# Casting late weights from step -1 on, and keeping all output weights on chip for the last eight output pieces

### What is the reference?

```python
xn = _layernorm(x)                       # x (8, 4096, 1024)
# recurrent branch s
xz = einsum('bld,ed->ble', xn, in_proj_w)          # 2048 channels
x_, z = split(xz); x_ = silu(dwconv(x_)); z = silu(dwconv(z))
dtr, Bm, Cm = split(x_proj(x_), [64, 16, 16])
delta = softplus(dt_proj(dtr) + dt_proj_b)
h = exp(delta * A) * h + (delta * x_) * B_t        # scan over l, 16 states a channel
y = sum_n(h * C_t) + D * x_
s = concat(y, z) @ out_proj_w.T
# expert branch g: 8 experts, top 2, and a shared one; width 512
expert_out = sum_k gate_k * (gelu(xn @ W1[e_k] + b1) @ W2[e_k] + b2)
shared = gelu(xn @ Ws1 + bs1) @ Ws2 + bs2
g = silu(expert_out + shared)
return x + s * g
```

### Which lines change?

The late pieces are cast in steps -1 to 8, eight a step, and the first waits for the early casts. For output pieces 8 to 15 all four quarters of the output weights are loaded once, in step 59, into four buffers (two of them the experts' w1 and w2, one their input xst); rows of the experts for these pieces move to other buffers. Output stores count on four semaphores instead of two. The identity and the convolution taps are loaded first, on the SP queue, and only they are waited for where nothing else is needed; the exponential of A moves to step -8.

```diff
--- before.py
+++ after.py
@@ -41,7 +41,7 @@
 
 LATE = [(w, e, h) for e in range(8) for w in ("w1", "w2") for h in range(4)] \
     + [("wout", q, h) for q in range(4) for h in range(4)]
-LATE_AT = dict(zip(range(-8, 12), [range(k, k + 4) for k in range(0, len(LATE), 4)]))
+LATE_AT = {s: range(8 * s + 8, 8 * s + 16) for s in range(-1, 9)}
 
 POST = {}
 
@@ -261,7 +261,9 @@
             return sb["ov_b"][:, :].bitcast(F32) if p % 2 else sb["ov_a"][:, :]
 
         def expert_rows(p, tb, k):
-            return (sb["w1"] if p >= 8 and tb else sb["ys3"])[:, k * 1024:(k + 1) * 1024]
+            if p >= 8 and tb:
+                return (sb["xsr"][:, 0:1024], sb["xsr"][:, 1024:2048], sb["hT"][:, 0:1024])[k]
+            return sb["ys3"][:, k * 1024:(k + 1) * 1024]
 
         def early_stage(k):
             return sb[("Bb", "Cb")[k % 4 // 2]][:, (k % 2) * 4096:(k % 2 + 1) * 4096].bitcast(F32)
@@ -314,7 +316,9 @@
         src = {"win": ap["w_in"], "wout": ap["w_out"], "w1": ap["w_w1"], "w2": ap["w_w2"]}
 
         def out_weights(p, q):
-            return sb["w2"][:, :] if p >= 8 and q % 2 else sb["wo"][:, :]
+            if p >= 8:
+                return sb[("wo", "w1", "w2", "xst")[q]][:, :]
+            return sb["wo"][:, :]
 
         def xc_slot(k):
             return sb["xc"][:, (k % NXC) * T:(k % NXC + 1) * T]
@@ -401,21 +405,24 @@
                     "p (k t) -> p k t", k=8),
                     in_=dr["yz"][h * 8:(h + 1) * 8, :, p * 256:(p + 1) * 256].rearrange(
                         "k p t -> p k t")).then_inc(*up16("yz", p, h))
-            if p <= 8:
+            if p < 8:
                 sp_wout(sp, p, 0)
 
         def sp_wout(sp, p, q):
-            if p >= 8 and q % 2:
-                sp.wait_ge(*(at("so", p, 1) if q == 3 else at("so", p - 1, 3) if p > 8 else
-                             at("w2", len(JOBS) - 1, 1)))
-            elif p >= 8:
-                sp.wait_ge(*(at("so", p, 0) if q else at("so", p - 1, 2 if p > 8 else 3)))
-            elif q:
+            if q:
                 sp.wait_ge(*at("so", p, q - 1))
             elif p == 0:
                 wait_late(sp, len(LATE))
-            sp.dma_start(out=out_weights(p, q), in_=dr["wout"][q, :, :]
-                         ).then_inc(*up16("wo%d" % (p >= 8 and q % 2), p, q))
+            sp.dma_start(out=out_weights(p, q), in_=dr["wout"][q, :, :]).then_inc(*up16("wo", p, q))
+
+        def sp_wout_all(sp):
+
+            sp.wait_ge(*at("so", 7, 3))
+            sp.wait_ge(*at("w1", len(JOBS) - 1))
+            for q in range(4):
+                if q == 2:
+                    sp.wait_ge(*at("w2", len(JOBS) - 1, 1))
+                sp.dma_start(out=out_weights(8, q), in_=dr["wout"][q, :, :]).then_inc(*up16("wr", q))
 
         def sp_ysh(sp, p, tb):
             t = 2 * p + tb
@@ -424,7 +431,7 @@
             if p > 8:
                 sp.wait_ge(*at("gm", p - 1, tb))
             elif p == 8 and tb:
-                sp.wait_ge(*at("w1", len(JOBS) - 1))
+                sp.wait_ge(*at("w2", len(JOBS) - 1, 1))
             elif t:
                 sp.wait_ge(*at("gm", (t - 1) // 2, (t - 1) % 2))
             sp.dma_start(out=expert_rows(p, tb, 2), in_=dr["ysh"][t * 128:(t + 1) * 128, :]
@@ -432,9 +439,9 @@
 
         def sp_out(sp, p, tb):
             t = 2 * p + tb
-            sp.wait_ge(*at("xa%d" % tb, p))
+            sp.wait_ge(*at("xa%d" % (p % 2 * 2 + tb), p))
             sp.dma_start(out=ap["out"][t * 128:(t + 1) * 128, :],
-                         in_=gated(p)[:, tb * 1024:(tb + 1) * 1024]).then_inc(*up16("st%d" % tb, p))
+                         in_=gated(p)[:, tb * 1024:(tb + 1) * 1024]).then_inc(*up16("st%d" % (p % 2 * 2 + tb), p))
 
         def sp_early(sp, k):
             if k >= 4:
@@ -550,7 +557,7 @@
                 sp_post_first(sp, 0)
                 sp_ysh(sp, 0, 0)
             if s == 59:
-                sp_wout(sp, 8, 1)
+                sp_wout_all(sp)
             for w in range(4):
                 for piece in POST.get(window_before(*window_before(s, w)), ()):
                     if piece[0] == "s" and piece[2] == 3:
@@ -573,20 +580,18 @@
                             sp_post_first(sp, p + 1)
                         if p < 8 and q < 3:
                             sp_wout(sp, p, q + 1)
-                        elif p >= 8 and q < 2:
-                            sp_wout(sp, p, q + 2)
-                        elif 8 <= p < 15:
-                            sp_wout(sp, p + 1, q - 2)
 
         def program_sp(sp):
+            sp.dma_start(out=sb["ident"][:, :], in_=ap["c_ident"]).then_inc(*up16("const1", "ident"))
+            sp.dma_start(out=sb["cv"][:, :], in_=ap["w_cv"]).then_inc(*up16("const1", "cv"))
             for t in range(6):
                 sp_x_rows(sp, t)
             for k in range(4):
                 sp_early(sp, k)
             for s in range(FIRST + 1, END + 1):
                 sp_step(sp, s)
-            for tb in range(2):
-                sp.wait_ge(*at("st%d" % tb, 15))
+            for k in range(4):
+                sp.wait_ge(*at("st%d" % k, 14 + k // 2))
 
 
         last = {"B0": ("init",), "B1": ("init",), "B2": ("init",), "B3": ("init",),
@@ -841,7 +846,7 @@
                 pr = pe_pair(pe, "sm", p, q)
                 if q == 0:
                     pe.wait_ge(*at("yz", p, 1))
-                pe.wait_ge(*at("wo%d" % (p >= 8 and q % 2), p, q))
+                pe.wait_ge(*(at("wr", 3) if p >= 8 else at("wo", p, q)))
                 wo = out_weights(p, q)
                 for tb in range(2):
                     for kc in range(16):
@@ -900,7 +905,7 @@
                         pe_block_ids(pe, LN_AT[s - 4] // 8)
 
         def program_pe(pe):
-            pe.wait_ge(*at("const", "iota"))
+            pe.wait_ge(*at("const1", "cv"))
             for s in range(FIRST, END):
                 pe_step(pe, s)
 
@@ -1063,7 +1068,7 @@
         def act_post_silu(act, p, tb):
             act.wait_ge(*at("gm", p, tb))
             if p >= 2:
-                act.wait_ge(*at("st%d" % tb, p - 2))
+                act.wait_ge(*at("st%d" % (p % 2 * 2 + tb), p - 2))
             elif p:
                 for k in range(4):
                     act.wait_ge(*at("xns%d" % k, 28 + k))
@@ -1127,12 +1132,13 @@
 
         def program_act(act):
             for nm, where in (("dtb", "w_dtb"), ("A_neg", "w_alog"), ("rs", "w_rs"),
-                              ("ident", "c_ident"), ("tri", "c_tri"), ("ones", "c_ones"),
-                              ("tab", "c_tab"), ("cv", "w_cv"), ("iota", "c_iota")):
+                              ("tri", "c_tri"), ("ones", "c_ones"), ("tab", "c_tab"),
+                              ("iota", "c_iota")):
                 act.dma_start(out=sb[nm][:, :], in_=ap[where]).then_inc(*up16("const", nm))
-            act.wait_ge(*at("const", "iota"))
-            act.activation(sb["A_neg"][:, :], sb["A_neg"][:, :], AF.Exp).then_inc(*up("A_pos"))
             for s in range(FIRST - 1, END):
+                if s == -8:
+                    act.wait_ge(*at("const", "iota"))
+                    act.activation(sb["A_neg"][:, :], sb["A_neg"][:, :], AF.Exp).then_inc(*up("A_pos"))
                 act_step(act, s)
 
 
@@ -1217,7 +1223,7 @@
         def dve_taps(dve, b):
 
             if b == 0:
-                dve.wait_ge(*at("const", "iota"))
+                dve.wait_ge(*at("const1", "cv"))
             for k in range(32):
                 op = dve.tensor_scalar(
                     sb["dA"][:, b * 2048 + k * 64:b * 2048 + (k + 1) * 64].bitcast(BF16),
@@ -1496,7 +1502,7 @@
             dve.memset(sb["cnt"][:, :], 0.0).then_inc(*up("ms", 0))
             dve.wait_ge(*at("ms", 0))
             for s in range(FIRST, END + 1):
-                if s == -8:
+                if s == -7:
                     dve.wait_ge(*at("A_pos"))
                     dve.tensor_scalar(sb["A_neg"][:, :], sb["A_neg"][:, :], -1.0, None, ALU.mult
                                       ).then_inc(*up("A_neg"))
@@ -1591,7 +1597,8 @@
             if p > 8:
                 gp.wait_ge(*at("gm", p - 1, tb))
             elif p == 8 and tb:
-                gp.wait_ge(*at("w1", len(JOBS) - 1))
+                for h in range(2):
+                    gp.wait_ge(*at("tX", len(JOBS) - 1, h))
             elif t:
                 gp.wait_ge(*at("gm", (t - 1) // 2, (t - 1) % 2))
             else:
@@ -1617,7 +1624,7 @@
             t = 2 * p + tb
             gp.wait_ge(*at("sm", p, 3))
             gp.dma_start(out=gated(p)[:, tb * 1024:(tb + 1) * 1024], in_=ap["x"][t * 128:(t + 1) * 128, :],
-                         accum_op=ALU.add).then_inc(*up16("xa%d" % tb, p))
+                         accum_op=ALU.add).then_inc(*up16("xa%d" % (p % 2 * 2 + tb), p))
 
         def gp_late_load(gp, k):
             gp.dma_start(out=sb["wo"][:, (k % 2) * 2048:(k % 2 + 1) * 2048].bitcast(F32), in_=late_piece(src, k)
@@ -1627,6 +1634,7 @@
 
             if k == 0:
                 gp.wait_ge(*at("b1d", 2))
```

(5 more changed lines are left out.)

### Where does the old version spend its time?

One profiled execution on the slowest core, in us unless ns is written; L12 is line 12 of the kernel. 1 busy time (PEld: TensorE's weight loads), 2 busy tenths in 40 slices (PEclk: granted clock), 3 DMA queues, 4 the chain that ended last, 5 costly groups with the idle time before them and its releaser, 6 DMA issues.

```text
span 2761.7 us, 35615 instructions; the slowest of 8 cores (2703.2 to 2761.7 us)
## 1 busy us (share of the span) xinstructions
PE 1780.2 (64%) x10204; PEld 930.0 (34%) x10204; DVE 2079.5 (75%) x1738; ACT 1551.2 (56%) x2353; POOL 1214.0 (44%) x899
## 2 busy tenths in 40 slices
PE   1353555555666677766776887788667886647665
PEld 1121222222332333333332443444333443324344
DVE  5412989897999899989998887688767887758710
ACT  2133555545665778768877676576656765734300
POOL 1333323223375466556623555356543563243521
PEclk9776787777888999989998898899988998967788
DMA  8989565557752544465464467665766758637777
GB/s 254 268 251 275 171 182 151 163 140 220 217 176 95 199 165 133 158 187 161 148 214 126 151 210 223 204 212 185 231 199 206 224 170 240 182 110 227 221 228 231
DMA packets 241831, 532.35 MB, mean 193 GB/s; under 512 B 23280, under 2 KB 130843, under 8 KB 220908
## 3 DMA queue, kind: packets, MB, share of 16 engines
q1 hardware_dynamic: 189820, 311.77, 36.3%
q0 software_dynamic: 50528, 217.91, 27.4%
q10 hardware_dynamic: 1296, 0.41, 0.1%
HBM read 418.13 MB, written 112.49 MB: 192 GB/s over the span
## 4 chain that ended last, share of the span: by engine, by line
PE 28%; DVE 20%; ACT 18%; issue 15%; DMA 13%; SPq 3%; POOL 1%; ACTq 1%; DVEq 1%; POOLq 0%
DVE P L1160 11%; PE B L597 9%; PE PB L597 9%; PE PA L597 9%; ACT dA L919 5%; DMA wo<-d_wout 3%; ACT L973 2%; DVE P L1168 2%; DMA Cb<-d_bc 2%; ACT L1031 2%; DMA w<-d_wout 2%; ACT xst L1022 1%; DVE bnst L1192 1%; ACT zt L973 1%; ACT L919 1%
## 5 line engine op out<-in xcount | busy, mean ns | idle before, releaser
L1160 DVE TENSOR_TENSOR_SCAN P<-dA,P 128x2057 bf16<-128x2057 f32 x256 | 1142.2, 4462 | 59.6 <-ACT dA L919 59.0
L919 ACT ACTIVATE dA<-delta,A_neg 128x512 f32<-128x512 f32 x1024 | 654.6, 716 | 13.7 <-DVE P L1160 12.9
L1539 POOL COPY cz<-P 128x8 bf16<-128x8 bf16 x112 | 129.5, 1156 | 720.9 <-DVE P L1160 720.9
L597 PE MATMUL B<-P,ident 128*128 128x512 bf16 x1024 | 313.0, 435 | 155.3 <-DVE P L1168 152.3
L1517 POOL DMA_INDIRECT w<-d_w,widx x92 | 322.0, 3500 | 166.4 <-PE PB L597 88.9
L1149 DVE TENSOR_TENSOR P<-u,Bb 128x2048 bf16<-128x2048 bf16 x256 | 309.9, 1210 | 39.7 <-DMA Bb<-d_bc 39.7
L1168 DVE TENSOR_TENSOR P<-P,Cb 128x2048 bf16<-128x2048 bf16 x256 | 314.7, 1229 | 5.8 <-DMA Cb<-d_bc 5.7
L950 ACT ACTIVATE xzh<-B 128x512 bf16<-128x512 f32 x128 | 75.5, 590 | 391.0 <-PE B L597 391.0
L597 PE MATMUL B<-xnt,win 128*128 128x512 bf16 x960 | 271.7, 433 | 11.9 <-ACT xpr L988 10.9
L597 PEld LDWEIGHTS B<-P,ident 128*128 128x128 bf16 x1024 | 101.5, 108 | 302.5 <-issue 237.5
L1176 DVE SCALAR_TENSOR_TENSOR delta<-B,dtb,spl 128x512 f32<-128x512 f32 x64 | 48.0, 750 | 199.6 <-ACT spl L937 192.7
(11 more groups left out here) (219 smaller groups left out, 3054.7 us busy)
## 6 DMA issues: line engine op xcount, KB each, us to landing
wo<-d_wout SPq DMA_DIRECT2D x48, 1024.0 KB
wo<-w_w POOLq DMA_DIRECT2D x64, 512.0 KB
win<-d_win SPq DMA_DIRECT2D x120, 256.0 KB
d_ys<-yo SPq DMA_DIRECT2D x92, 256.0 KB
d_w<-ys POOLq DMA_DIRECT2D x64, 256.0 KB
Bb<-d_bc SPq DMA_DIRECT2D x32, 512.0 KB, 10.6
Cb<-d_bc SPq DMA_DIRECT2D x32, 512.0 KB
ov_c<-d_yz SPq DMA_DIRECT2D x32, 512.0 KB
```

The costliest lines, as they stand in the source:

```text
L597: return pe.matmul(out, lhsT, rhs, start=first, stop=end, skip_group_check=True)
L919: op = act.activation(sb["dA"][:, (Q % 3) * QW + n * SEG + 2:(Q % 3) * QW + (n + 1) * SEG], sb["delta"][:, (s % 2) * T:(s % 2 + 1) * T], A ...
L1160: dve.tensor_tensor_scan(P, sb["dA"][:, (Q % 3) * QW:(Q % 3) * QW + QN], P, 0.0, ALU.mult, ALU.add).then_inc(*up("sc", Q))
L1539: gp.tensor_copy(view(sb["cz"], Q % 32 * 10 + 1, [[10, 2], [2, 4]]), view(sb["P"], (Q % 4) * QW + SEG, [[QW, 2], [SEG, 4]])).then_inc(*up( ...
```

### How fast was the old version?

| | us |
|---|---|
| median of 3 runs | 2770.97 (2748.21 to 2785.12) |
| the profiled execution's own time | 2763.29 |
| its span (core 6, the slowest) | 2761.7 |
| spans of the 8 cores | 2703.2 to 2761.7 |
| busy: TensorE | 1780.2 (64%) |
| busy: VectorE | 2079.5 (75%) |
| busy: ScalarE | 1551.2 (56%) |
| busy: GpSimd | 1214.0 (44%) |
| moved by DMA | 532.35 MB, mean 193 GB/s |

### What was predicted before the run?

The prediction took data transfer to bound the front, nearly full DMA engines in steps 0 to 8, and TensorE to remain at the end: 2771 - 60 + 20 - 35, about 2695 us, range 2645 to 2750.

### Did it help?

New time over old: 0.9689, so faster.

The changed kernel takes 2670.5 us (median of 4 runs, 2662.4 to 2690.1) against 2762.0 us before (median of 4, 2748.2 to 2785.1): ratio 0.9689, interval 0.9642 to 0.9736.

The account below looks back on a forecast made before the run.

Parts of the forecast that it names:

- The front: Up to the first scan, about 260 us: 28 late pieces (21.5 MB, about 80 us of transfer) leave; 60 us less.
- The constants: In the front: ScalarE's 27.4 us wait for the last constant ends, counted within the front's 60 us.
- Steps 0 to 9: Steps 0 to 8, eight late pieces each instead of four: slower loads, 2 us a step, 20 us more in all.
- The end: Steps 59 to the end: keeping output weights removes 28 MB and TensorE's waits; 45 us less, net 35 us.
- the one load of 4 MB ahead of output piece 8: At the end, ahead of output piece 8: this load holds TensorE about 10 us.
- The way in which it could have been slower: Steps 0 to 8 each grow by 15 us, front gains only 40: about 2830 us; slower overall given 0.04.

### Why was the prediction right, and where its reasons were not?

The forecast was 2695 us (2645 to 2750), as the sum of a shorter front, slower steps 0 to 8 and a shorter end. Measured: 2670.5 us, ratio 0.969 (0.964 to 0.974). **The main cause of the gain is that transfers were taken out of the two stages in which transfers were waited for:** the front to the first scan fell from 253.1 to 207.2 us (means over the eight cores), with 53.6 MB moved instead of 68.0, and the stage behind the last scan from 127.8 to 93.9 us, with 15.8 MB instead of 30.8. Moving the late weights alone gave 42.6 us of the first; keeping the output weights on chip alone gave 34.4 us at the end.

Part of the closeness is luck. The forecast counted 75 us of gain, and the stages of the profiled executions add up to 75 us, but 14 us too much in the front were made up by 15 us in the middle that it didn't count. The medians are 91.5 us apart, and the stages leave the last 16 us unplaced.

- **The front, forecast 60 us less, measured 45.9.** The reason, that the first scan waits on bytes, held. (The waits of 121.7 and 77.1 us that it set beside the row of 75 to 150 us are those of the whole front.) The front moved 68.0 MB at 269 GB/s before and 53.6 MB at 259 after; 14.4 MB at 269 GB/s are 54 us, of which the lower rate took 8 back. With the casts left out of the kernel before and its transfers kept, 71.0 MB went ahead of the first scan, and it came at 265.5 us, later and not earlier: GpSimd's casts were not what it waited for. The failing step is the number of bytes. It counted 28 pieces (21.5 MB, 80 us, of which it took 60) as gone, but step -1, which lies ahead of the first scan, has eight pieces now: 31 pieces were cast before that scan and 10 are now, so 21 left the front.
- **The constants, counted as part of the front's gain.** Wrong as a cause: ScalarE did wait 27.4 us for the last constant, but with their loading alone changed the first scan came at 250.9 us instead of 253.1. VectorE's wait for rows of x grew from 77.1 to 87.1 us: in this front, where the DMA share is 0.94, a wait that ended earlier was followed by a longer one for the next transfer.
- **Steps 0 to 9, forecast 20 us more, measured 19.4.** Right in size, wrong in mechanism for the larger part, so the size is luck too. The prediction charged slower loads, 2 us in each step. With the casts left out in both kernels, eight pieces a step cost 8.4 us more than four, all of it in steps 7 and 8, where rows of B and C are loaded, and nothing in steps 1 to 6 (279.1 us in both). The other 11.0 us come from GpSimd's casts, with which steps 1 to 6 took 294.1 us instead of 279.8 before (a part of it comes back in other steps). Executions of the same steps 0 to 9 differ by up to 4 us, so the split into 8 and 11 is rough; which steps each falls in is not. The casts lengthen some of VectorE's instructions: the multiplication with B took 1238 ns before, 1495 ns after and 1199 ns with no casts. VectorE was busy 408.5, 431.5 and 391.3 us in those ten steps, which last 470 to 489 us.
- **The gain of steps 10 and 11 was left out of the sum.** They had four pieces each before and have none now: 39.8 and 40.7 us became 36.9 and 37.0, 6.6 us. With the transfers kept and only the casts left out of the kernel before they take 36.9 us each, so what they gain is the casts' cost. The whole stretch of steps 10 to 58 fell by 15.0 us; the remaining 8 are not explained. With the late pieces alone moved that stretch took 1667.9 us, and with the change and no casts 1671.3, against 1669.0 before and 1654.0 after, so they are most likely the spread between executions.
- **The end, forecast 35 us less, measured 33.9.** Right, and for the reason given. With the 28 MB loaded again, each quarter a whole piece ahead and into its own buffer, the stage took 122.9 us, near the 127.8 us of before. TensorE waited for transfers 33.8 us before, 33.1 with this reload and 7.6 with the weights kept. So the bytes were the cost, not that two buffers loaded too late. Some 8 of the 33.9 us are shorter matmul time (79.6 to 71.3 us busy), which the prediction didn't have and no run explains. Two details failed: the forecast took 45 us of gain less 10 us for the one load of 4 MB ahead of output piece 8, but steps 59 to 63 took 206.3 us before and 206.5 after. Neither that load nor a gain shows there.
- **The way in which it could have been slower, by GpSimd handing carries to the scan too late,** did not come. GpSimd waited 134.6 us for scans in steps 0 to 9 on the slowest core (277.3 before), so it was ahead of them. VectorE's waits for GpSimd's carries in those steps were 6.0 us before and 0.2 after, means over the cores.

How the cast and VectorE meet is seen in one stretch of the changed kernel. The timeline of core 4, VectorE and then GpSimd (start, duration, engine, line, operation):

```profile
342.80 4.45 DVE L1166 TENSOR_TENSOR_SCAN P<-dA,P 128x2057 bf16<-128x2057 f32 x1 [0.35 <-ACT dA L924]
347.15 2.00 DVE L1155 TENSOR_TENSOR P<-u,Bb 128x2048 bf16<-128x2048 bf16 x1
349.07 1.21 DVE L1174 TENSOR_TENSOR P<-P,Cb 128x2048 bf16<-128x2048 bf16 x1
```

```profile
344.53 3.54 POOL L1644 CAST ys<-wo 128x1024 bf16<-128x1024 f32 x1 [1.71 <-DMA wo<-w_w]
350.06 1.13 POOL L1644 CAST ys<-wo 128x1024 bf16<-128x1024 f32 x1 [0.36 <-DMA wo<-w_w]
```

The cast that starts inside the scan takes 3.54 us; the one at 350.06, at the end of the multiplications, takes 1.13. The first ends at 348.07 us, and the multiplication that began at 347.15 takes 2.00 us where it takes 1.20 alone. The scan isn't slowed: 4.45 us, as with no cast beside it.

The trace shows the two taking turns. In steps 0 to 9, on all cores, 133 casts started inside a scan. All but three ended 0.83 us behind the scan's end, whether they had started 0.01 or 4.5 us into it, so they took 1.06 to 5.27 us. The multiplication behind such a scan took 1.99 us (median), behind the others 1.20. A scan that found a cast running when it started took 4.86 us instead of 4.44. The 138 casts that started beside the statistics of the normalisation, which read one tile, took 1.03 to 1.06 us, and the statistics took 676 ns before and 675 after. One tile is no safe sign, though: the normalisation's scaling reads one too, and took 802 ns without casts, 1191 before and 1011 after.

This agrees with the Trainium skill, "GPSIMD Engine Reference", section "Key points": GpSimd shares its SBUF interfaces with VectorE, with contention for VectorE's instructions "in a 2-port perf mode or with two SBUF inputs". The page gives no size; here it is about 0.8 us for a multiplication behind a cast that was held by the scan.

### What carries over to other kernels?

Where a stage is held by transfers (here a DMA share of 0.94 at 260 GB/s in the front, 0.77 at 230 GB/s at the end), take bytes out: 14 MB less gave 46 us in the front and 15 MB less 34 us at the end. Loading the same bytes earlier gave 5 us of those 34, and ending an engine's wait of 27 us in the front gave 2 us. Count the bytes up to the event that ends the stage, not by step numbers. Work moved out of such a stage comes down in another: look there not only at the share of the DMA engines but at what the moved work's engine does to the one that bounds the stage, and judge by that one's busy time and by the time of the step, since freed busy time may turn into other waits (40 us of busy time gave 13 us here). And read a change as small as 10 us by stages: in the whole time it was lost here, since steps that the edit didn't touch took 1654 us in one execution and 1671 in another.

### What did the runs show of the hardware?

- A GpSimd cast of 128x1024 from float32 to bf16 took 1.04 us beside instructions of VectorE that it doesn't disturb. Started inside a scan that reads two tiles it took up to 5.27 us: it ended 0.83 us behind the scan. The multiplication of two bf16 tiles of 128x2048 that followed took 1.99 us instead of 1.20, the scan itself 4.45 us as alone. A scan that started while a cast ran took 4.86 us.
- What VectorE's delay by casts costs the kernel depends on the step: in steps 0 to 9 leaving out eight casts a step gained 12.7 us in all, and leaving out four 1.7 us, which is within the spread; in steps 10 and 11 leaving out four a step gained 6.7 us.
- In the front, with all eight cores at work, a core moved 253 to 272 GB/s (means over the cores of eight kernels), and the first scan came at 207 us with 53.6 MB moved ahead of it, at 253 us with 68.0 MB and at 265 us with 71.0 MB.
